# The outset of an eight-core macaron layer: page order, zero matmuls, a quartered first block, early scales

**Trace summary.** The page is one execution under the profiler, slowest core; times in us unless marked ns, Lnnn a source line. Parts: engine busy times, 40 slices in busy tenths (PEclk is TensorE's granted clock), DMA queues, the critical chain, the costliest instruction groups (busy, mean ns, idle before and its releaser), DMA issues.

```text
span 2642.7 us, 40211 instructions; the slowest of 8 cores (2629.9 to 2642.7 us)
## 1 busy us (share of the span) xinstructions
PE 2587.1 (98%) x14392; PEld 1346.9 (51%) x14392; DVE 1383.2 (52%) x1639; ACT 704.2 (27%) x1128; POOL 258.2 (10%) x434
## 2 busy tenths in 40 slices
PE   6999999999999999999999999999999999999997
PEld 3444444444444444444444446767664447676743
DVE  6666666487746663245787433333337243333352
ACT  3444444301511111103555431111111331111110
POOL 0022222200011111001000000000010000000010
PEclk9999999999999999999999999999999999999999
DMA  6765545475067886574633303444487205444572
GB/s 201 162 208 166 181 141 171 149 209 175 25 161 227 220 230 160 117 208 120 131 89 87 96 25 105 148 136 145 135 249 206 103 28 148 132 147 137 146 243 106
DMA packets 217185, 394.59 MB, mean 149 GB/s; under 512 B 72224, under 2 KB 96800, under 8 KB 216224
## 3 DMA queue, kind: packets, MB, share of 16 engines
q1 hardware_dynamic: 172192, 220.55, 31.0%
q0 software_dynamic: 44368, 169.90, 20.7%
q10 hardware_dynamic: 432, 1.57, 0.2%
HBM read 288.40 MB, written 106.95 MB: 150 GB/s over the span
## 4 chain that ended last, share of the span: by engine, by line
PE 93%; DMA 3%; DVE 2%; issue 1%; ACT 1%; DVEq 0%; SPq 0%; POOL 0%; ACTq 0%; POOLq 0%
PE ps L1120 29%; PE ps L1176 15%; PE ps L1245 14%; PE ps L1021 12%; PE ps L1143 11%; PE ps L1277 7%; PE ps L1074 3%; DMA wl<-k2c_scr 2%; DMA xh<-x_in 0%; DMA qtr<-qn 0%; PE ps L1271 0%; PE ps L1292 0%; PE ps L1310 0%; DVE qsm L2214 0%; DVE d0w L1745 0%
## 5 line engine op out<-in xcount | busy, mean ns | idle before, releaser
L1120 PE MATMUL ps<-act,wl 128*128 128x512 f16 x3584 | 774.2, 379 | 2.3 <-DVE act L1774 2.3
L1120 PEld LDWEIGHTS ps<-act,wl 128*128 128x128 fp8e4 x3584 | 350.5, 98 | 425.8 <-issue 3.6
L1143 PE MATMUL ps<-act,wl 128*128 128x512 f16 x1536 | 334.5, 379 | 0.0
L1176 PE MATMUL ps<-act,wl 128*128 128x256 f16 x2048 | 241.9, 273 | 0.0
L1143 PEld LDWEIGHTS ps<-act,wl 128*128 128x128 fp8e4 x1536 | 150.3, 98 | 177.8
L1245 PE MATMUL ps<-wl,act 128*128 128x512 fp8e4 x1024 | 223.5, 379 | 3.1 <-DMA wl<-k2c_scr 3.1
L1021 PE MATMUL ps<-xnf,d0v 128*128 128x512 f16 x1024 | 221.7, 379 | 0.0
L1176 PEld LDWEIGHTS ps<-act,wl 128*128 128x128 fp8e4 x2048 | 200.4, 98 | 26.6
L1421 ACT ACTIVATE act<-ps,deriv 128x512 f16<-128x512 f32 x192 | 131.7, 687 | 197.7 <-PE ps L1021 197.6
L1176 PE MATMUL ps<-ex,wl 128*128 128x256 f16 x1536 | 183.4, 273 | 0.0
L1245 PE MATMUL ps<-wl,hid 128*128 128x512 fp8e4 x768 | 168.5, 381 | 4.7 <-DMA wl<-k2c_scr 4.7
(11 more groups left out here) (188 smaller groups left out, 2588.9 us busy)
## 6 DMA issues: line engine op xcount, KB each, us to landing
wl<-k1c_scr SPq DMA_DIRECT2D x304, 256.0 KB, 3.2
wl<-k1e_scr SPq DMA_DIRECT2D x128, 256.0 KB, 2.8
k1c_scr<-wl POOLq DMA_DIRECT2D x112, 256.0 KB, 2.9
wl<-k2c_scr SPq DMA_DIRECT2D x112, 256.0 KB, 6.2
stg<-k SPq DMA_DIRECT2D x64, 256.0 KB, 6.2
bs<-k1c_scr SPq DMA_DIRECT2D x32, 512.0 KB, 7.7
k1e_scr<-bs POOLq DMA_DIRECT2D x64, 256.0 KB, 6.1
hid_scr<-hst POOLq DMA_DIRECT2D x56, 256.0 KB, 3.1
```

What stands on the lines that cost most here:

```text
L1120: m = e.matmul(bank[b], wl1[:, slot(hp, r), c, :], act[:, L1_B[p], c, :], start=(i < 3 and c == 0), stop=(c == 15), skip_group_check=True)
L1143: m = e.matmul(out, wl1[:, slot(hp, r), c, :], act[:, L1_B[p], c, :], start=(c == 0), stop=(c == 15), skip_group_check=True)
L1176: m = e.matmul(out[:, side * 256:side * 256 + 256], wl1[:, slot(hp, r), 8 * side + c, :], src[:, c, :], start=(s < 3 and side == 0 and c = ...
```

**Starting point.**

| what | value |
|---|---|
| median of three runs | 2650.34 us |
| the three runs | 2647.75, 2650.34, 2678.43 us |
| span of the profiled execution, slowest core (core 2) | 2642.7 us |
| spans of the eight cores in it | 2629.9 to 2642.7 us |
| TensorE busy with matmuls | 2587.1 us, 98% of the span |
| VectorE busy | 1383.2 us, 52% |
| ScalarE busy | 704.2 us, 27% |
| TensorE in the chain that ended last | 93% |
| TensorE busy, 0 to 10 us | 0.00 us |
| TensorE busy, 10 to 20 us | 3.03 us |
| TensorE busy, 20 to 30 us | 6.95 us |
| TensorE busy, 40 to 50 us | 7.22 us |

**Computes.**

```python
def _conn_dense(kernel_bool, x):
    w = jnp.where(kernel_bool, jnp.float32(1.0), jnp.float32(-1.0))
    return x @ w

def _L0_ffn_ref(x, k0, k1, k2, s0, s1, s2):      # x: (8, 2048, 1024)
    h = jnp.concatenate([x, -x], axis=-1)
    h = s0 * _conn_dense(k0, h)                  # 2048 -> 4096
    h = jax.nn.relu(h) * 2
    h = s1 * _conn_dense(k1, h)                  # 4096 -> 4096
    h = jax.nn.relu(h) * 2
    return s2 * _conn_dense(k2, h)               # 4096 -> 1024

x = x + 0.5 * _L0_ffn_ref(_layernorm(x), k0, k1, k2, s0, s1, s2)
x = x + _L0_attn_ref(_layernorm(x), Wq, Wk, Wv, Wo, bo)   # causal linear attention
x = x + 0.5 * _L0_ffn_ref(_layernorm(x), k0, k1, k2, s0, s1, s2)
```

**Patch.** The first eight pages are all issued by SyncE, in order: 0 to 3 ahead of the first two k0 blocks, 4 to 7 behind them; GpSimd's loads of later pages wait for page 7. TensorE multiplies zeros (`warm`, into a bank that is overwritten later) 24 times ahead of the first transpose and 4 times behind each of the first four. Block 0 is subtracted in four quarters, each with a signal of its own, and each of steps 0 to 3 waits for its quarter. The scales are worked out ahead of page 0, and ScalarE runs one logarithm on a constant ahead of page 0.

```diff
+    warm = at_("warm", TMP, [128, 512], F16)
+    def n_dsub(nb):
+        return nb + 4
...
@@ SyncE
             e.dma_start(out=idn[:], in_=id_d).then_inc(id_in, 16)
-            for c in (0, 3):
+            for c in range(4):
                 load_page(e, c)
...
                     load_u8(0)
-                    e.wait_ge(page_in[3], 16)
                     load_u8(1)
-                    e.wait_ge(u8_in[0], 32)
-                    load_page(e, 6)
+                    for c in range(4, 8):
+                        load_page(e, c)
...
@@ GpSimd
             e.dma_start(out=scol[:, 0:3], in_=sv_d).then_inc(sw_in, 16)
-            load_page(e, 2)
-            e.wait_ge(page_in[2], 16)
-            load_page(e, 5)
-            e.wait_ge(page_in[5], 16)
+            e.wait_ge(page_in[7], 16)
             for k in range(3):
                 load_pg(k)
...
@@ TensorE
+            def keep_busy(count):
+                for _ in range(count):
+                    e.matmul(bank[3], warm[:, 0:128], warm[:], start=True, stop=True,
+                             skip_group_check=True)
...
                         if hp == 0 and step == 0:
+                            e.wait_ge(setup_dve, 6)
+                            keep_busy(24)
                             for c in range(4):
                                 transposes(0, c)
+                                keep_busy(4)
...
-                                    e.wait_ge(d_sub, nb + 1)
+                                    e.wait_ge(d_sub, n_dsub(nb) if nb else 1)
...
+                            if hp == 0 and nb == 0 and th == 0 and q:
+                                e.wait_ge(d_sub, q + 1)
...
@@ ScalarE
-            load_page(e, 1)
-            e.wait_ge(page_in[1], 16)
-            for c in (4, 7):
-                load_page(e, c)
             e.wait_ge(setup_dve, 3)
+            e.activation(out=lnvar[:, 15:16], in_=epsc[:, 0:1], func=AF.Ln, bias=epsc[:, 0:1])
...
@@ VectorE
+                if nb == 0:
+                    for q in range(4):
+                        a, b = (u8[:, 0, i, :].rearrange("p (c n) -> p c n", n=512)
+                                [:, :, q * 128:(q + 1) * 128] for i in range(2))
+                        e.tensor_tensor(out=d0w[:, 0, :, q * 128:(q + 1) * 128], in0=a, in1=b,
+                                        op=ALU.subtract, saturate=False).then_inc(d_sub, 1)
+                    return
...
+            e.memset(warm[:], 0.0).then_inc(setup_dve, 1)
+            e.wait_ge(sw_in, 16)
+            (the seven small operations that make deriv, moved here unchanged)
             for c in range(4):
                 stats(0, c)
                 if c:
                     apply(0, c - 1)
             apply(0, 3)
             make_d0(0)
-            e.wait_ge(sw_in, 16)
-            (the seven small operations that make deriv)
             make_d0(1)
```

More of the change, by code:

```diff
@@ L520, in load_u8 @@
                 if nb >= 2:
-                    e.wait_ge(d_sub, nb - 1)
+                    e.wait_ge(d_sub, n_dsub(nb - 2))
                 for i in range(2):
@@ L729, in keep_d0 @@
             def keep_d0(nb):
-                e.wait_ge(d_sub, nb + 1)
+                e.wait_ge(d_sub, n_dsub(nb))
                 e.dma_start(out=d0_d[nb], in_=d0w[:, nb % 3, :, :]).then_inc(d_kept[nb % 3], 16)
@@ L1384, in build @@
                 if g == 0:
-                    e.wait_ge(d_sub, 8)
+                    e.wait_ge(d_sub, n_dsub(7))
                 src, sign = {0: (stg[b][0][:, 0], 1), 4: (stg[b][0][:, 1], 1),
@@ L1682, in _ @@
                     tr_out(c - 1)
-            e.wait_ge(setup_dve, 12)
+            e.wait_ge(setup_dve, 13)
             for hp in range(4):
@@ L2298, in _ @@
             e.memset(halves[:, 1:2], 0.5).then_inc(setup_dve, 1)
+            e.memset(warm[:], 0.0).then_inc(setup_dve, 1)
+            e.wait_ge(sw_in, 16)
+            e.tensor_scalar(out=deriv[:, 0:2], in0=scol[:, 0:2], scalar1=0.0, scalar2=None,
+                            op0=ALU.is_gt).then_inc(setup_dve, 1)
+            e.tensor_scalar(out=deriv[:, 2:4], in0=scol[:, 0:2], scalar1=0.0, scalar2=None,
+                            op0=ALU.is_lt).then_inc(setup_dve, 1)
+            e.wait_ge(setup_dve, 8)
+            e.tensor_tensor(out=deriv[:, 0:2], in0=deriv[:, 0:2], in1=deriv[:, 2:4],
+                            op=ALU.subtract).then_inc(setup_dve, 1)
+            e.wait_ge(setup_dve, 9)
+            e.tensor_tensor(out=deriv[:, 2:4], in0=deriv[:, 0:2], in1=scol[:, 0:2],
+                            op=ALU.mult).then_inc(setup_dve, 1)
+            e.wait_ge(setup_dve, 10)
+            e.scalar_tensor_tensor(out=deriv[:, 2:3], in0=deriv[:, 2:3], scalar=8.0 / H1_SCALE,
+                                   in1=deriv[:, 3:4], op0=ALU.mult, op1=ALU.mult
+                                   ).then_inc(setup_dve, 1)
+            e.tensor_scalar(out=deriv[:, 1:2], in0=deriv[:, 1:2], scalar1=2 * H1_SCALE,
+                            scalar2=None, op0=ALU.mult).then_inc(setup_dve, 1)
+            e.wait_ge(setup_dve, 12)
+            e.tensor_tensor(out=deriv[:, 2:3], in0=deriv[:, 2:3], in1=scol[:, 2:3],
+                            op=ALU.mult).then_inc(setup_dve, 1)
             for c in range(4):
@@ L2304, in _ @@
             make_d0(0)
-            e.wait_ge(sw_in, 16)
-            e.tensor_scalar(out=deriv[:, 0:2], in0=scol[:, 0:2], scalar1=0.0, scalar2=None,
[L2310 to L2327, removed]
             make_d0(1)
```

**Effect.** The kernel needs nearly the same time, 0.20% less.

The changed kernel took 2642.71 us as a median of 16 runs beside 2647.70 us of the kernel before. The ratio is 0.9980 with a 95% interval of 0.9973 to 0.9988: 5.3 us less by the ratio, between 3.2 and 7.1 us. The forecast was 2646.4 us, 3.9 us less than the 2650.3 us that it started from.

The account below looks back on a forecast made before the run. The prediction took the start of step 8, behind TensorE's and VectorE's competing chains, as what counts: near 41.6 us instead of 45.49, 3.9 us sooner. All else the same, 2650.3 us becomes 2646.4, likely between 2638 and 2654.

Parts of the forecast that it names:

- only the start of step 8 counts: From 45 us on TensorE hardly waits, so what counts is how much sooner step 8 starts, 45.49 us before.
- the zeros save most of 2.7 us: TensorE's first 48 matmuls took 13.08 us where 10.4 was possible; the zeros should save most of these 2.7 us.
- part is lost again: First products start near 21.5 us, but part of what they win is lost waiting for pages 4 to 7.
- the quarters give at most 1.2 us by themselves: Block 0's subtraction: TensorE may start after 1.1 us instead of 4.43, but the fourth page's evacuation caps this at 1.2 us.
- VectorE's chain limits once TensorE is early: VectorE's chain, page 0 at 8.86 us to the last normalised page at 41.57 us, limits once TensorE is early.
- the clock loss behind step 8: The clock loss behind 45.49 us probably stays, as the zeros don't reach there.
- The sum for core 2: Start of step 8: page 0 at 9.4 us, plus about 10, 9, 11 and 2, gives 41.6 us, 3.9 us sooner.
- the one on the scales: Scales leave VectorE's chain between the blocks, about 1.6 us; page 0 now waits for their input, near 9 us, and their operations.
- a less crowded start: At the outset, with a less crowded start, page 0 was estimated at 9.4 us.
- some 2 us of waits saved: Out of VectorE's chain come some 2 us of waits for page 2 and for ScalarE.
- The strongest way to the other side: Scales' input lands near 14 us, one queue brings pages late, VectorE is held back 5 us beyond the estimate: 2652 us.

**Why the forecast held, and the step of it that didn't.**

The main cause of the measured outcome: the first product that needs all eight pages, step 8 of the first layer, starts 2.97 us sooner (45.82 to 42.85 us, mean of the cores), because two chains ahead of it were shortened together, and the lead is carried on (3.14 us at 912 us). TensorE's chain (first product earlier, no slow clock) alone moves it by 0.36 us: so much did a kernel with only the zeros and the quarters gain, which is within the scatter between cores. The page order, early scales and early logarithm without them gained 1.41 us. In time the first took 0.9993 of the kernel before (0.9982 to 1.0003), the second 1.0000 (0.9989 to 1.0011), both together 0.9980. Together the start of step 8 moved by 2.97 us, more than the 1.77 of the sum. The excess of 1.2 us is about two standard errors of such a sum, and the rows show a way for it: each chain waits for the other, TensorE for pages and blocks of VectorE, VectorE for reciprocal deviations that ScalarE works out only behind evacuations of TensorE's steps. Ahead of the last page that second wait was 1.83 us before and is 0.28 us now.

Point by point:

- That from 45 us on only the start of step 8 counts: held for the first 912 us, and isn't shown for the whole. By step 8 3.0 us had been won, 3.3 us at 134 us and 3.1 at 912. The timed runs say 5.3 us (3.2 to 7.1), and the forecast of 3.9 lies inside; some 2 us of the 5.3 aren't explained. The base of 2650.3 us was a median of three runs and 2.6 us above that of all 16, so the absolute forecast of 2646.4 us lies 3.7 us above the measured 2642.7, in its range.
- That the zeros save most of 2.7 us over the first 48 products, and part is lost again: held. On core 2 they took 10.52 instead of 13.08 us. In the mean of the cores taking the zeros out lengthened them by 2.2 us (10.52 to 12.69) and put step 8 off by only 0.56 us, so about three quarters were lost again. The two speeds in the trace are 8 products in 1.73 us (216 ns each) and, on core 2 before, weight loads at 24.45, 24.88 and 25.30 us, 0.43 us apart. The Trainium skill, "TensorE: Matmul & The Clock Gate", section "Wait — 56ns, not 53.3ns?", states 215.7 and 426.7 ns for 512 columns at 2.4 and 1.2 GHz. The trace agrees.
- That the quarters give at most 1.2 us by themselves: without zeros, in the new page order, they moved the first product by 1.56 us and step 8 by 1.00. What they give beside the zeros has only a hint, 0.2 and 0.4 us on two cores.
- That VectorE's chain limits once TensorE is early: held. With zeros and quarters alone TensorE waited 0.78, 0.69 and 1.61 us on core 2 for block 1, page 4 and its evacuation, and while the first product came 1.56 us sooner, step 8 came only 0.36 us sooner.
- That the clock loss behind step 8 stays: held in the main. From step 8 to the evacuation of step 20 seven of eight cores took 24.1 us or more before, and five in the changed kernel; the others took 22.70.
- The sum for core 2: page 0 at 9.4 us, then about 10 + 9 + 11 + 2, was said to give 41.6 us and adds up to 41.4. Measured were 41.93 us, but from 8.15 us and 10.66 + 8.9 + 10.0 + 4.3. The last term was mis-sized by more than 2 us: the forecast counted one transpose and one evacuation behind the last normalised page, where page 6's evacuation had first to make room (TensorE waits 1.40 us for it, then 1.37 us for page 7's). The kernel before already had 3.9 us there, from 41.57 to 45.49 us, with the same two waits (the second is in the earlier trace rows):

```profile
43.51 0.61 PE L967 MATMUL ps<-idn,qb 128*128 128x128 f16 x8 [1.27 <-ACT xnf L1407]
```

  Errors of the other sign hid that, 1.25 us at page 0 and 1.0 us over the last four pages; that the sum came out within about half a us is luck.
- The step that failed is the one on the scales. The forecast had them cost half a us ahead of page 0 and save 1.6 us behind block 0, a good part of the gain. Put back between the blocks, with everything else of the change in, page 0 was taken 2.00 us sooner, 1.74 us came back behind it, and step 8 started 0.48 us sooner, not later. The early scales are no part of the gain; whether they cost anything at step 8 is within the scatter. What the forecast missed is that the new page order makes page 0 land sooner as well (at 6.80 us in the changed kernel, mean of the cores, against 8.25 before), so that a wait for a 1.5 KB input, which landed at 7.65 us, became the head of the chain.
- The page order, which the forecast named as a less crowded start and as part of some 2 us of waits saved, carries more: with the loads spread over three engines again, step 8 came 1.37 us later, and the kernel took 0.9993 of the time before (0.9982 to 1.0005), no longer told from it. 0.96 of the 1.37 us are the scales' input landing later ahead of page 0. Between two kernels that both have the scales between the blocks, the new order with the early logarithm started step 8 3.09 us sooner, of which the logarithm's part ahead of page 0 is 0.3 us. The Trainium skill, "DMA: Bandwidth & Descriptors", section "Issuing engines are not separate DMA queues", says that transfers run on the same 16 engines whichever engine starts them, and interleave, and that issuing from several saves only issue time. The trace agrees: issued from three engines the third page landed at 12.85 us on core 2, behind the fourth at 11.36, and on five of the eight cores VectorE waited for it, 0.7 to 2.9 us; issued in order from one engine, all four had landed by 11.41 us on core 2, and no core waited for the third.

The strongest way to the other side, scales' input near 14 us and late pages, didn't come about: the input landed at 6.74 us on core 2.

**What to carry to other kernels.**

At the start of a kernel, follow every engine's chain to the first instruction that needs all of the input, and shorten the two longest together: one alone won 0.4 or 1.4 us of the start of step 8 here, both 3.0. Work moved in front of the operation that takes the first data costs its whole wait there, also that for a small transfer of its own: the scales cost 2.0 us in front and 1.7 behind. Issue the first data in the order of its use. A faster clock or an earlier first product is worth only what reaches the next point where TensorE has to wait.

**What the runs showed of the hardware.**

- A 1.5 KB transfer needed 5.1 to 7.6 us from issue to landing at the outset on core 2, over the kernels here; in the changed kernel, with 5.1 us, it needed longer than the first 512 KB page, which landed 4.6 us after its issue.
- Zero products ahead don't keep the clock by themselves. In the changed kernel the 24 zeros end at 8.97 us on core 2, TensorE then idles 3.41 us, and its granted clock in the stretch from 10 to 20 us is 0.83; the first transposes take 1.01 us for eight, as without zeros, and 0.61 us from the third page on. With the four zeros behind each page the high level of 2.4 GHz is back before the first real product, where 48 products take 10.52 us on all eight cores, beside 12.0 to 13.4 in the kernel without zeros:

```profile
10.00:20.00 10.00, 6.70 (x47) 3.93 (x48) 8.41 (x15) 4.91 (x12) 0.00 (x0) 0.83 0.98 325
20.00:30.00 10.00, 9.60 (x45) 4.13 (x44) 9.66 (x8) 3.41 (x7) 2.10 (x4) 1.00 0.83 268
```

(stretches of core 2, changed kernel: bounds, length, busy us and instructions of PE, PEld, DVE, ACT and POOL, then granted clock, DMA share, GB/s.) In the kernel before the granted clock reads 1.00 from 20 to 30 us on core 2 although the products run 0.43 us apart until 29.14 us; so close to the start the pace of the products, and not this column, tells the level.

- Behind step 8, where TensorE has idled twice for 1.4 us, some cores fall to the low level of 1.2 GHz and others don't. From step 8 to the evacuation of step 20 a core takes 22.70 us or some 24.0 to 24.4, in four cases over the kernels of the table 25.6: one of eight cores took 22.70 before, three in the changed kernel, six with the scales put back. In the kernel before these are core 2 (24.39 us) and core 3 (22.70 us), the same columns as above:

```profile
40.00:50.00 10.00, 7.22 (x37) 3.15 (x36) 6.85 (x6) 5.21 (x10) 0.00 (x0) 0.83 0.13 33
```

```profile
40.00:50.00 10.00, 7.22 (x50) 3.74 (x49) 7.19 (x6) 6.09 (x10) 0.00 (x0) 1.00 0.01 1
```

  What decides it, these runs don't show.
